# A dense-mask graph attention network: three source chunks of five go first, and the maxima of three chunks' sources come in two pieces instead of three

**Profile.** One profiled execution on the slowest core, in us unless ns is written; L12 is line 12 of the kernel. 1 busy time (PEld: TensorE's weight loads), 2 busy tenths in 40 slices (PEclk: granted clock), 3 DMA queues, 4 the chain that ended last, 5 costly groups with the idle time before them and its releaser, 6 DMA issues.

```text
span 2424.2 us, 41276 instructions
## 1 busy us (share of the span) xinstructions
PE 2057.1 (85%) x16242; PEld 1867.6 (77%) x16242; DVE 1952.3 (81%) x2505; ACT 1896.8 (78%) x2581; POOL 342.1 (14%) x711
## 2 busy tenths in 40 slices
PE   5674688898998898989889898898898989988997
PEld 3664578787887788878878887787888878877885
DVE  6798799878887888888779887896798788878542
ACT  2896467887887788878778887887788878877884
POOL 2000012111211111111111112211111112011100
PEclk8555698999999999999999999999999999999997
DMA  4000000000000000000000000000000000000000
GB/s 102 1 1 2 1 1 1 1 2 1 1 1 2 1 1 1 2 1 1 1 2 1 1 1 2 1 1 1 2 1 1 2 1 1 1 10 1 11 22 18
DMA packets 20514, 12.81 MB, mean 5 GB/s; under 512 B 4123, under 2 KB 19698, under 8 KB 20314
## 3 DMA queue, kind: packets, MB, share of 16 engines
q1 hardware_dynamic: 14308, 7.84, 1.2%
q10 hardware_dynamic: 5782, 1.87, 0.4%
q0 software_dynamic: 224, 0.40, 0.1%
HBM read 6.90 MB, written 3.20 MB: 4 GB/s over the span
## 4 chain that ended last, share of the span: by engine, by line
PE 37%; issue 22%; DVE 17%; ACT 7%; POOL 6%; DVEq 0%; POOLq 0%; ACTq 0%
PE psum L1976 24%; DVE ring L1822 9%; DVE largest L1798 7%; PE psum L1957 6%; ACT psum L2140 3%; PE psum L1890 2%; ACT ring L2147 2%; PE psum L1875 1%; DVE peak L1806 1%; POOL node_major L1707 1%; PE psum L1927 1%; PE psum L1936 1%; POOL dst_cols L1744 1%; POOL dst_cols L1734 1%; ACT drop_row L2119 1%
## 5 line engine op out<-in xcount | busy, mean ns | idle before, releaser
L1976 PE MATMUL psum<-hidden,ring 125*125 125x129 f32 x11250 | 1532.3, 285 | 33.2 <-ACT held_sums L2164 27.7
L1976 PEld LDWEIGHTS psum<-hidden,ring 125*125 125x125 f32 x11250 | 1377.0, 194 | 109.6 <-issue 45.5
L1822 DVE SCALAR_TENSOR_TENSOR ring<-psum,counts 125x625 f32<-125x625 f32 x1125 | 866.9, 803 | 385.4 <-PE psum L1957 380.7
L2140 ACT ACTIVATE psum<-drop_row,al_drop 125x625 f32<-125x625 f32 x1125 | 849.3, 784 | 368.3 <-DVE ring L1822 365.0
L1798 DVE SCALAR_TENSOR_TENSOR largest<-counts,al_tiny,largest 125x625 f32<-125x625 int8 (+1 forms) x752 | 870.7, 1159 | 8.6
L2147 ACT ACTIVATE ring<-ring 125x1250 f32<-125x1250 f32 x563 | 694.8, 1234 | 0.9 <-DVE ring L1822 0.8
L1957 PE MATMUL psum<-dst_rows,src_rows 125*125 125x512 bf16 x2250 | 498.4, 304 | 50.7 <-ACT psum L2140 49.0
L1957 PEld LDWEIGHTS psum<-dst_rows,src_rows 125*125 125x125 bf16 x2250 | 273.7, 139 | 72.9 <-ACT psum L2140 60.0
L429 PE MATMUL psum<-code_hot,lane_hot 128*125 128x100 bf16 x784 | 102.8, 312 | 42.6 <-DVE code_hot L373 42.6
L429 PEld LDWEIGHTS psum<-code_hot,lane_hot 128*125 128x125 bf16 x784 | 95.4, 213 | 50.1 <-DVE code_hot L373 50.0
L1707 POOL TENSOR_TENSOR node_major<-held_sums,denom 125x640 f32<-125x640 f32 x45 | 71.6, 1591 | 348.6 <-DVE denom L1835 348.6
(11 more groups left out here) (162 smaller groups left out, 1153.0 us busy)
## 6 DMA issues: line engine op xcount, KB each, us to landing
hidden<-in_x ACTq DMA_DIRECT2D x5, 280.0 KB
windows_d<-packed SPq DMA_DIRECT2D x1, 1400.0 KB
hidden<-in_x SPq DMA_DIRECT2D x5, 280.0 KB
out<-hidden SPq DMA_DIRECT2D x5, 280.0 KB
weights<-in_L_gnn_conv_W SPq DMA_DIRECT2D x1, 576.0 KB, 6.7
att<-in_L_gnn_conv_att_src SPq DMA_DIRECT2D x1, 576.0 KB, 7.2
att<-in_L_gnn_conv_att_dst SPq DMA_DIRECT2D x1, 576.0 KB, 7.2
layer_weights<-in_L_gnn_conv_W SPq DMA_DIRECT2D x8, 64.0 KB, 1.7
```

Source lines behind the costliest of these rows:

```text
L1822: nc.vector.scalar_tensor_tensor(out=ring[0:LANES, n % RING, :], in0=bent(n), scalar=0.0, in1=counts[:, t, chunk_columns(c)], op0=ALU.min, ...
L1976: last = nc.tensor.matmul(sums(i), ring[0:LANES, n % RING, LANES * i:LANES * (i + 1)], hidden[0:LANES, l % 2, t, :], start=first and i % 3 ...
L2140: nc.scalar.activation(bent(n), drop_row[:, G % ROWS_KEPT, :], ACT.Relu, bias=al_drop[:, l % 2, t, 0:1]).then_inc(bent_ready, 1)
```

**Old kernel.**

| | before |
|---|---|
| time, median of three | 2423.97 us |
| profiled execution's own time | 2426.24 us |
| its span | 2424.2 us |
| TensorE (PE) busy | 2057.1 us, 85% |
| VectorE (DVE) busy | 1952.3 us, 81% |
| ScalarE (ACT) busy | 1896.8 us, 78% |
| GpSimd (POOL) busy | 342.1 us, 14% |
| mean granted TensorE clock | 0.925 of full speed |

**Task.**

```python
def _gat_conv(x, src, dst, W, a_src, a_dst, b, n):
    h = x @ W
    al_s = h @ a_src
    al_d = h @ a_dst
    e = jax.nn.leaky_relu(al_s[src] + al_d[dst], NEG_SLOPE)
    m = jax.ops.segment_max(e, dst, num_segments=n)
    ex = jnp.exp(e - m[dst])
    denom = jax.ops.segment_sum(ex, dst, num_segments=n)
    alpha = ex / (denom[dst] + EPS)
    out = jax.ops.segment_sum(alpha[:, None] * h[src], dst, num_segments=n)
    return out + b
...
for i in range(9):
    h = jax.nn.relu(_gat_conv(h, src, dst, conv_W[i], conv_att_src[i], conv_att_dst[i], conv_b[i], n))
```

**Change tried.** The early part of the sources becomes 15 tiles (three chunks) instead of 20, so groups 0 and 1 have 15 slots each, and groups 2 and 3 have 10 each. In the eight layers after the first, the maxima of the sources of chunks 0, 1 and 2 come in pieces of 1250 and 1875 target columns where they came in 1250, 625 and 1250; chunks 3 and 4 keep four pieces. A layer then has 70 pieces instead of 85. In the first layer all pieces stay at 625 columns or 1250 as before (100 of them), and 15 instead of 20 stand ahead of the first row, six more behind it and ahead of the first mask. The row of group 1 is turned in the layer before. The turn of a row, its turn back and its spread each get a slot of their own in a table; they were 0, 4 and 6 slots after one number, and are now 0, 5 or 6, and 7 or 8 in all layers but for the first layer's group 1.

```diff
-EARLY = TILES - PER
+EARLY = TILES - 2 * PER
...
-ROW_TURNS = (114, 0, 17, 24, 38, 64, 81)
-FINISH_PE = ((55, 57, 57, 57, 58, 58, 62), (72, 74, 74, 74, 75, 75, 79), (88, 90, 90, 90, 91, 91, 95),
-             (107, 109, 109, 109, 110, 110, 122), (7, 9, 9, 9, 10, 10, 15))
...
-RECIPROCALS = (51, 56, 80, 105, 5)
+ROW_TURNS = ((113, 118, 120), (122, 127, 129), (145, 150, 152), (153, 159, 161), (163, 169, 171), (187, 192, 194), (206, 211, 213))
+FIRST_TURNS = ((), (5, 9, 11)) + tuple(tuple(at - SLOTS for at in row) for row in ROW_TURNS[2:])
+FINISH_PE = ((53, 55, 55, 55, 56, 56, 60), (72, 74, 74, 74, 75, 75, 79), (90, 92, 92, 92, 93, 93, 97),
+             (107, 109, 109, 109, 110, 110, 131), (133, 135, 135, 135, 136, 136, 141))
...
+RECIPROCALS = (48, 56, 80, 105, 130)
...
-MAXIMA = (spaced(across(0, 0, TWO) + across(0, TWO, THREE) + across(0, THREE, ALL)[0:2], 59 - SLOTS, 76 - SLOTS)
-          + spaced(across(1, 0, TWO) + across(1, TWO, THREE) + across(0, THREE, ALL)[2:5], 76 - SLOTS, 92 - SLOTS)
-          + spaced(across(2, 0, TWO) + across(2, TWO, THREE), 92 - SLOTS, 110 - SLOTS)
-          + spaced(across(3, 0, ONE), 111 - SLOTS, 114 - SLOTS) + spaced(across(3, ONE, TWO), 116 - SLOTS, 0)
-          + spaced(across(1, THREE, ALL), 0, 11)
-          + spaced(across(4, 0, ONE), 11, 16) + spaced(across(4, ONE, TWO), 16, 22)
-          + spaced(across(3, TWO, THREE) + across(4, TWO, THREE) + across(2, THREE, ALL), 22, 38)
-          + spaced(across(3, THREE, ALL) + across(4, THREE, ALL), 38, 59))
-MAXIMA_FIRST = ([(-1, *piece) for p in range(4) for piece in across(p, 0, ONE)]
-                + spaced([piece for p in range(4) for piece in across(p, ONE, TWO)], 0, 9)
...
+MAXIMA = (spaced(across(0, 0, TWO) + across(0, TWO, ALL)[0:3], 59 - SLOTS, 76 - SLOTS)
+          + spaced(across(1, 0, TWO) + across(0, TWO, ALL)[3:5] + across(1, TWO, ALL)[0:2], 76 - SLOTS, 94 - SLOTS)
+          + spaced(across(2, 0, TWO) + across(1, TWO, ALL)[2:5] + across(2, TWO, ALL)[0:2], 94 - SLOTS, 117 - SLOTS)
+          + spaced(across(3, 0, ONE), 117 - SLOTS, 122 - SLOTS) + spaced(across(3, TWO, THREE), 122 - SLOTS, 4)
+          + spaced(across(3, ONE, TWO), 4, 10) + spaced(across(2, TWO, ALL)[2:3], 10, 12)
+          + spaced(across(4, 0, ONE), 12, 17) + spaced(across(4, ONE, TWO), 17, 23)
+          + spaced(across(2, TWO, ALL)[3:5] + across(4, TWO, THREE), 23, 36)
+          + spaced(across(3, THREE, ALL) + across(4, THREE, ALL), 36, 59))
+MAXIMA_FIRST = ([(-2, *piece) for p in range(3) for piece in across(p, 0, ONE)]
+                + [(-1, *piece) for piece in across(0, ONE, TWO) + across(1, ONE, TWO)[0:1]]
+                + spaced(across(1, ONE, TWO)[1:5] + across(2, ONE, TWO), 0, 4)
...
```

More of the change, by code:

```diff
@@ L1746, in _ @@
                 split_columns(0, 0)
+                split_columns(0, 1)
                 for l in range(LAYERS):
                     last_layer = l == LAYERS - 1
-                    split_columns(l, 1)
                     if l:
@@ L1774, in _ @@
                         split_columns(l + 1, 0)
+                        split_columns(l + 1, 1)
                 divide(LAYERS - 1, CHUNKS - 1)
@@ L1842, in _ @@
                 for m, (slot, t, a, b) in enumerate(maxima_of(0)):
-                    if slot < 0:
+                    if slot == -2:
                         take_max(0, m)
                 columns(0, 0)
+                for m, (slot, t, a, b) in enumerate(maxima_of(0)):
+                    if slot == -1:
+                        take_max(0, m)
                 for n in range(LAYERS * SLOTS):
@@ L1856, in _ @@
                             take_max(l + 1, m)
[L1857 to L1862, removed]
+                    for k, g, (turn, turn_back, spread_at) in turned_at(n):
+                        if n == turn + 1:
+                            columns(k, g)
+                    for k, c, at, when in finished_at(n, RECIPROCALS):
+                        if at == when:
+                            reciprocals(k, c)
                     if l == LAYERS - 1 and slot in ADD_X:
@@ L1910, in turn_largest @@
                     pe.wait_ge(maxed, maxima_ahead(l) + maxima_until(maxima_of(l), c, past))
-                    if l == 0 and g < 2:
+                    if l == 0 and g == 0:
                         pe.wait_ge(src_rows_ready, CHUNKS)
@@ L1915, in turn_largest @@
                         pe.wait_ge(hidden_ready, chunk_number(l, 3) + 1)
-                    elif g == 1:
-                        pe.wait_ge(src_rows_ready, chunk_number(l, 3) + 1)
                     elif g == 2:
@@ L1968, in add_tiles @@
                         if first and t == 0:
-                            pe.wait_ge(hidden_ready, CHUNKS * (l + 1) - 1)
+                            pe.wait_ge(hidden_ready, CHUNKS * l + EARLY // PER)
                         if first and t:
@@ L1989, in free_for_nodes @@
                         pe.wait_ge(sigmoid_ready, 3)
-                    elif c == 3:
-                        pe.wait_ge(src_rows_ready, chunk_number(l + 1, 2) + 1)
+                    elif c > 2:
+                        pe.wait_ge(src_rows_ready, chunk_number(l + 1, c - 1) + 1)
                     else:
-                        pe.wait_ge(drop_ready, (group_number(l, 4), group_number(l, 5), group_number(l, 6), 0, group_number(l + 1, 1))[c] + 1)
+                        pe.wait_ge(drop_ready, group_number(l, 4 + c) + 1)
                 def finish_next(l, c):
@@ L2003, in finish_next @@
                     if c == 3:
-                        pe.wait_ge(drop_ready, group_number(l + 1, 0) + 1)
+                        pe.wait_ge(drop_ready, group_number(l + 1, 1) + 1)
                     turn_sources(f)
@@ L2041, in _ @@
                     for n in pair:
-                        l, slot = divmod(n, SLOTS)
-                        last_layer = l == LAYERS - 1
                         subtract_peak(n)
[L2045 to L2058, removed]
+                        for k, c, at, steps in finished_at(n, FINISH_PE):
+                            if k == LAYERS - 1:
+                                steps = DECODER_PE[c] if c < CHUNKS - 1 else ()
+                            if at in steps[0:1]:
+                                parts[k, c] = finish_decoder(c) if k == LAYERS - 1 else finish_next(k, c)
+                            for _ in range(steps.count(at)):
+                                next(parts[k, c])
+                        for k, g, (turn, turn_back, spread_at) in turned_at(n):
+                            if n == turn:
                                 turn_largest(k, g)
-                            if slot == turned + 4:
+                            if n == turn_back:
                                 turn_columns(k, g)
-                            if slot == turned + 6:
+                            if n == spread_at:
                                 spread_row(k, g)
@@ L2208, in _ @@
                     for n in pair:
[L2209 to L2223, removed]
+                        for k, c, at, steps in finished_at(n, FINISH_ACT):
+                            if k == LAYERS - 1:
+                                steps = DECODER_ACT[c] if c < CHUNKS - 1 else ()
+                            if at in steps[0:1]:
+                                parts[k, c] = finish_decoder(c) if k == LAYERS - 1 else finish_next(k, c)
+                            for _ in range(steps.count(at)):
+                                next(parts[k, c])
+                        for k, g, (turn, turn_back, spread_at) in turned_at(n):
+                            if n == turn_back - 1:
                                 copy_dst_rows(k, g)
@@ L2226, in _ @@
                                     raise_shift(k, g - 2)
-                            if slot == turned + 5:
+                            if n == spread_at - 1:
                                 copy_drop_row(k, g)
@@ L2279 @@
               if PLACES[slot][2] == GROUPS[PLACES[slot][0]][2] - 1}
-ROW_TURNS = (114, 0, 17, 24, 38, 64, 81)
-FINISH_PE = ((55, 57, 57, 57, 58, 58, 62), (72, 74, 74, 74, 75, 75, 79), (88, 90, 90, 90, 91, 91, 95),
-             (107, 109, 109, 109, 110, 110, 122), (7, 9, 9, 9, 10, 10, 15))
[L2284 to L2287, removed]
-RECIPROCALS = (51, 56, 80, 105, 5)
+ROW_TURNS = ((113, 118, 120), (122, 127, 129), (145, 150, 152), (153, 159, 161), (163, 169, 171), (187, 192, 194), (206, 211, 213))
+FIRST_TURNS = ((), (5, 9, 11)) + tuple(tuple(at - SLOTS for at in row) for row in ROW_TURNS[2:])
+FINISH_PE = ((53, 55, 55, 55, 56, 56, 60), (72, 74, 74, 74, 75, 75, 79), (90, 92, 92, 92, 93, 93, 97),
+             (107, 109, 109, 109, 110, 110, 131), (133, 135, 135, 135, 136, 136, 141))
+FINISH_ACT = ((52, 55, 55, 56, 59), (71, 74, 74, 75, 78), (89, 92, 92, 93, 96), (106, 109, 109, 110, 130), (132, 135, 135, 136, 140))
+DECODER_PE = tuple((p, p + 3, p + 5, p + 7) for p in (53, 72, 90, 107))
+DECODER_ACT = tuple((p - 1, p + 1, p + 3, p + 5) for p in (53, 72, 90, 107))
```

(24 more changed lines are left out.)

**Outcome.** Faster: a run takes 4.4% less time than it did.

The changed kernel took 2317.95 us (median of four runs, 2316.83 to 2321.49), against 2424.18 us for the kernel before (2423.67 to 2425.56). The ratio is 0.9563, with a 95% interval of 0.9547 to 0.9580. The forecast was 2407 us with a range of 2388 to 2422, so the sign was right and the size was wrong by a factor of six: 106 us were gained where 17 were forecast.

A forecast was written before the change was run, and what follows sets the result against it. The prediction took TensorE as the nearest bound, with no engine full. It summed 2424.0 - 4.6 (start) - 7.5 (VectorE's work) - 5 (later turning back) to about 2407 us, range 2388 to 2422.

The forecast's parts named there:

- The bound: In the nine layers: TensorE is the nearest bound, idle about 24 us per layer, mostly behind chains through VectorE and GpSimd.
- the later turning back: Each row is turned back a slot later after its turn: most of TensorE's 79.9 us wait vanishes, counted at 5 us.
- parting the switches between groups: Groups 2 and 3 with ten slots instead of five part switches that stood close together; no time given.
- VectorE's relief: Larger pieces, 15 tiles in eight layers: 30 us less VectorE work, a quarter counted, about 7.5 us.
- Five pieces fewer ahead of the first row: At the start: about 4.6 us go; the six pieces behind the row fit into VectorE's wait of 6.58 us.
- The way to the slower side: Slots 113 to 141 crowded: two more TensorE waits of 1.3 us and more at eight borders, near 2432 us; slower 0.10.

**Why the prediction had the sign and missed the size.**

**The main cause.** TensorE no longer stalls ahead of the matmuls that turn the rows of maxima back. Each row of maxima goes through a chain of small steps on VectorE and GpSimd, and then TensorE turns it back. TensorE takes its matmuls in the order of the program, so a turning back that comes up too early holds up all slots behind it: in the 7 us around the end of one such stall of 3.66 us, VectorE was busy for 1.47 us. With the turning back and the spread alone put back to 4 and 6 slots after the turn, one or two slots earlier, in the otherwise changed kernel, the time was 2382.66 us against 2317.95, or 64.7 us of the 106. A delay by one slot in the kernel before, with its old split and old pieces and with a few other steps moved by a slot or two to make room, brought 2425.4 to 2380.5 us, or 44.9. So this part is worth 45 to 65 us, by what else has been done.

**The bound.** The prediction said that TensorE is the nearest bound, idle for some 24 us of each layer behind chains through VectorE and GpSimd. That held, and with it the sign: its idle time fell by 87.4 us and its busy time by 20.8 us, which together make the 108 us by which the profiled span fell (2424.2 to 2316.0).

**The term that failed: the later turning back was counted at 5 us.** The prediction had the wait in hand, 79.9 us over 63 groups, and saw that a slot is longer than the mean wait. Then it discounted the wait sixteenfold, as waits for masks and bends would take over. The mean was misread as well. Only 40 of the 63 rows waited, for 2.0 us each and up to 3.2, as this line of the kernel before has it (total us, times, longest us):

```profile
PE psum L1936 <- POOL dst_cols L1744: 79.9, 40, 3.2
```

Other waits did take over, but nothing like fifteen sixteenths. With the distances put back in the changed kernel, the waits ahead of the turning back and the spread were 103.2 us instead of 47.4, 55.8 more, and TensorE's whole idle time was 47.2 us more. With the delay brought into the kernel before, the same waits fell by 50 us and the whole idle time by 27.6, as TensorE waited longer for two of ScalarE's steps, the bends of the slots and the copies of a group's sums. So between half and five sixths of the wait that went was real idle time. The prediction gave no figure for its discount.

**A term that it put at nothing: TensorE's clock.** In the 7 us around the end of one stall of 3.66 us the granted clock was 0.54. In the kernel with the distances put back, the mean clock was 0.919 against 0.934, and the same 16242 matmuls were busy for 19.5 us more (2055.8 against 2036.3). With the delay in the kernel before, the clock rose from 0.925 to 0.939 and the busy time fell by 22.9 us. These two are figures of single profiled executions, but they go the same way. What the lower level costs is in the kernel before, in the 18 matmuls ahead of such a stall and in those behind it:

```profile
1255.52 2.21 PE L1976 MATMUL psum<-hidden,ring 125*125 125x129 f32 x18
...
1261.68 0.50 PE L1936 MATMUL psum<-ident_b,dst_cols 125*125 125x125 bf16 x5 [3.14 <-POOL dst_cols L1744]
...
1262.02 3.81 PE L1976 MATMUL psum<-hidden,ring 125*125 125x129 f32 x18
```

They take 2.21 us where the granted clock is 1.00 (1255.5 to 1257.7) and 3.81 us where it is 0.56 (1262.0 to 1265.9). By the Trainium skill, "TensorE: Matmul & The Clock Gate", section Terms, the penalty of throttled time is that time x (1 - K/N), half of it at 1.2 GHz. Mean clocks of 0.919 and 0.934 over spans of 2382.7 and 2316.0 us make 386 and 306 us at the lower level (span x (1 - clock) x 2), so by that rule, as an estimate, the 80 us more would cost 40. Measured were 19.5 us of busy time, half of that; why it is only half is not shown. Nor does every wait bring the lower clock: with three needed pieces of maxima made late, TensorE idled for 19.7 us more at the same mean clock of 0.934.

**The term that was missed: the maxima ahead of group 0's turn.** Group 0's row of maxima is the first that a layer needs. With 20 early tiles, that row needed chunk 3's maxima, made in slots 111 to 113 ahead of the turn at 114, and TensorE waited 29.3 us in all for VectorE's pieces; with 15 tiles 4.9 us are left. The prediction spoke of the split only as parting the switches between groups and gave it no time. Making three of the five needed pieces just ahead of the turn again in the changed kernel, with no more work, cost 21.0 us (2338.98), for 19.9 us more of this wait. The split with its slots, without the new distances and the larger pieces, took 2386.2 us, 39.2 less than before.

**VectorE's relief was counted at 7.5 us and is worth nothing that was measured.** With all pieces of 1875 columns cut again into 625 and 1250, the kernel took 2317.42 us. Two things went wrong. The saving of 30 us was too large: VectorE's busy time differed by 9.7 us. A part of that is that the durations shown of neighbouring instructions overlap, by 0.08 us at the end of the piece of 1875 columns in the last section, which 120 instructions fewer would make about 10 us (an estimate). And a share of the path is no price: VectorE still had slack between masks, 302 us of idle ahead of them. The larger pieces also hold GpSimd longer (last section); TensorE's wait for GpSimd's columns is 27.3 us with them and 18.4 without. With the old distances the cut pieces did take 3.6 us more (2386.24 against 2382.66), which the spread of the runs nearly covers.

**Five pieces fewer ahead of the first row were counted at 4.6 us and gave 1.9.** The first reduction did come earlier, from 246.14 to 241.75 us, but the first mask only moved from 253.80 to 251.90. The six pieces put behind the row do fit into VectorE's wait, of which 4.08 us are left. What they cost is GpSimd's: its steps from the first to the start of TensorE's turning back took 1.65 us before (247.30 to 248.95) and 4.14 us after (242.91 to 247.05), because most of them now run beside a piece. The prediction had these pieces as free.

**The way to the slower side did not come.** The prediction feared that the rows and finishing steps crowded into slots 113 to 141 would make TensorE wait more at each border. The idle time ahead of the turns of maxima fell instead, from 67.4 to 26.5 us.

**What stays open.** About 20 us of the 106 are in neither the distances (64.7) nor the late maxima (21.0). Other waits of TensorE fell too. Those that ended with ScalarE's copy of the spread row (`drop_row`) made 28.2 us before, ahead of the turns of maxima, of finished nodes and of source columns, and make 8.2 now; with the distances put back they stay low, at 2.7 us, so they go with the split and its slots. The wait for bends fell from 49.0 to 35.8 us. Neither was isolated, and the two tested parts need not add up.

**What to carry to other kernels.**

Where one engine carries every unit of work in order, take most of the idle time just ahead of its side tasks as time of the kernel, until an experiment shows otherwise. Here 50 and 56 us of such waits were worth 45 and 65 us, a part of it by the higher clock; they were removed by moving a step one or two slots down the list, with the chain itself no shorter. Look next at what must be finished just ahead of such a task and make that early. Less work on an engine that waits between its tasks may be worth nothing by itself: 120 fewer instructions on VectorE changed the time by 0.5 us, less than its spread.

**What the runs showed of the hardware.**

Beside a VectorE instruction with two inputs in SBUF, a small step of GpSimd lasts until that instruction ends. In the changed kernel's order of time:

```profile
1210.67 0.23 POOL L1740 TENSOR_TENSOR dst_cols<-dst_rest,nothing 125x10 bf16<-125x10 f32 x1
1210.90 2.16 DVE L1799 SCALAR_TENSOR_TENSOR largest<-counts,al_tiny,largest 125x1875 f32<-125x1875 int8 x1
1210.98 2.15 POOL L1742 TENSOR_TENSOR dst_rest<-dst_rest,dst_cols 125x10 f32<-125x10 f32 x1
1212.98 1.52 DVE L1823 SCALAR_TENSOR_TENSOR ring<-psum,counts 125x625 f32<-125x625 f32 x2
1213.21 0.23 POOL L1744 TENSOR_TENSOR dst_cols<-dst_rest,nothing 125x10 bf16<-125x10 f32 x1
1213.50 0.50 PE L1938 MATMUL psum<-ident_b,dst_cols 125*125 125x125 bf16 x5 [1.09 <-POOL dst_cols L1744]
```

A step of 10 elements per lane takes 0.21 to 0.24 us beside a mask, which reads one input from PSUM, and 2.15 us beside the piece of 1875 columns, which has `counts` and `largest` in SBUF; beside a piece of 625 it takes up to 0.86. The Trainium skill says so in "SBUF — State Buffer", section SBUF: two separate sides: an operation of VectorE with two SBUF inputs and one of GpSimd that reads SBUF share a port pair by an exclusive lock, held for the whole instruction. These rows agree, with 2.15 us beside 2.16. So a larger piece makes the longest hold-up of a GpSimd chain longer, which may be one reason why fewer and larger pieces didn't help here; that was not tested by itself.
